# Regrouping the layer 1 attention block and splitting the last attention into three parts in a four-layer transformer kernel on eight Trainium2 cores

### What does this kernel compute?

```
x = x + L0_xattn(norm(x), ctx); x = x + L0_ffn(norm(x))      # cross attention; experts
x = x + L1_xattn(norm(x), ctx)                               # the block of this change
x = x + L1_ffn(norm(x))                                      # quantised, with maxima over all sequences
x = x + L2_xattn(norm(x), ctx); x = x + L2_ffn(norm(x))      # 16 heads of 64; small units
x = x + L3_xattn(norm(x), ctx, mask)                         # the last attention: 16 heads of 8
x = x + L3_ffn(norm(x))                                      # experts

def L1_xattn(x, context):
    z = self_attn(x);            x = layer_norm(x + z, ln1_g, ln1_b)
    z = cross_attn(x, context);  x = layer_norm(x + z, ln2_g, ln2_b)
    z = relu(x @ fc1_w + fc1_b) @ fc2_w + fc2_b
    return layer_norm(x + z, ln3_g, ln3_b)
# in both attentions of layer 1 a sequence's length is the number of nonzero energies of its first
# query row; keys at or behind it are hidden (self_attn also hides later keys)

def L3_xattn(q_input, kv_input, key_padding_mask):           # 16 heads, size 8
    sim = q k^T / sqrt(8); sim = where(mask, lowest, sim)
    return softmax(sim) v, joined over heads, @ W_O + b_O
```

### Which lines change?

In `layer_one_attention`: the energies and shares of the self attention are formed as 64 by 64 halves side by side, counting and hiding are done on all rows at once; the shift of the last norm is added by VectorE; normalisation leaves gain and shift to ScalarE, which applies them as it copies the turned rows out (`affine_rows`, `tail_rows`); `join` adds rows from the turned copy. In the loop the padding row is written by ScalarE (`padding`), the weighed output is scaled by ScalarE, `length` sums three one-column products, and the third bank's turn comes after it. The tail works in groups of 3, 3 and 2 tiles, of which the first runs inside the loop down to its hidden layer. SP loads this core's context at the end of this block, not in the next. The runs of `keep_busy` change. In `combine_heads` and `attend_sets` z is formed in token rows and needs no turning; weights and the first turned context of the last attention are loaded during `attend`; only the first set's keys are copied in `combine_heads`; the mask is scaled by ScalarE; the second sequence's keys are projected at the end of `combine_heads`, split by ScalarE and GpSimd before the loop, and its values projected in groups 0 and 1. The turned energies come in three parts of four products, in two bank pairs in turn.

The core of the diff:

```diff
-        sp.dma_start(own.gain, t["L1_xattn_ln1_g"].partition_broadcast(128)).then_inc(l2.self_in, 16)
+        sp.dma_start(own.gain, t["L1_xattn_ln1_g"].unsqueeze(1)).then_inc(l2.self_in, 16)
+        GROUPS = ((0, 3), (3, 6), (6, 8))
...
+                sp.wait_ge(e_ps, BANKS * PAIRS)
+                self.load_turned_context(sp, l2, 0)
+                sp.wait_ge(o_ps, PAIRS)
+                self.load_values_context(sp, l2, 0)
...
-                g.tensor_tensor(X[:, :, :], X[:, :, :], wide(gb[:, 1, 1, :], PAIRS), ALU.add).then_inc(xb_in, 1)
-                for k in range(2):
-                    g.wait_ge(done, 3 + 2 * k)
-                    g.tensor_tensor(XR[:, tiles(k), :], XN[:, tiles(k), :], wide(row[:, :], FOUR), ALU.add
-                                    ).then_inc(xr_in, 1)
...
+                def turned_shares(k):
+                    pe.wait_ge(p_done, k + 1)
+                    for j in range(FOUR):
+                        for p in (0, HALF):
+                            mm = pe.matmul(PS[p:p + HALF, TURNED[k], HALF * j:HALF * j + HALF],
+                                              EM[p:p + HALF, FOUR * k + j, :], ident[p:p + HALF, p:p + HALF],
+                                           start=True, stop=True)
+                    mm.then_inc(at_ps, 1)
...
-                    pe.matmul(PS[:, 3 * u, LEN_AT:LEN_AT + BANKS], self.pick[:, :], count[:, u, :], start=True, stop=True
-                              ).then_inc(len_ps, 1)
+                    for b in range(BANKS):
+                        mm = pe.matmul(PS[:, 3 * u, LEN_AT:LEN_AT + 1], self.pick[:, :], count[:, u, b:b + 1],
+                                       start=(b == 0), stop=(b == BANKS - 1))
+                    mm.then_inc(len_ps, 1)
...
+                for n in range(PAIRS):
+                    if n == FOUR:
+                        pe.wait_ge(qt_in, 4)
+                    energies(n, n % 2)
                     if n == 0:
                         head_turn(1)
                     if n == 1:
                         head_ask(1)
+                        self.keep_busy(pe, SIDE, 3)
+                    if n == 2:
+                        self.keep_busy(pe, SIDE, 6)
+                    if n == 5:
                         tail_turn(0)
+                    if n == 7:
+                        tail_hidden(0)
+                    if n >= 1:
+                        turned(n - 1, (n - 1) % 2, (0, 1))
+                    length(n, n % 2)
+                    if n >= 1:
+                        turned(n - 1, (n - 1) % 2, (2,))
+                    if n == 5:
+                        tail_join(0)
+                    if n == 7:
+                        tail_out(0)
                     if n >= 2:
                         weighed(n - 2, n % 2)
+                    if n == 6:
+                        tail_rows(0)
+                weighed(PAIRS - 2, 0)
                 tail_turn(1)
+                turned(PAIRS - 1, 1, range(BANKS))
                 tail_join(1)
-                self.keep_busy(pe, 2, 18)
+                weighed(PAIRS - 1, 1)
+                self.keep_busy(pe, 2, 2)
+                tail_turn(2)
                 tail_rows(1)
+                tail_join(2)
                 tail_hidden(1)
+                self.keep_busy(pe, 2, 2)
                 tail_out(1)
+                tail_rows(2)
+                self.keep_busy(pe, 2, 3)
+                tail_hidden(2)
+                self.keep_busy(pe, 2, 3)
+                tail_out(2)
                 self.keep_busy(pe, 2, 8)
...
-                self.keep_busy(pe, 2, 14)
+                self.keep_busy(pe, 2, 4)
...
+                def padding(n, u):
+                    act.wait_ge(len_in, n + 1)
+                    if n >= 1:
+                        act.wait_ge(top_in, n)
+                    act.activation(pad[:, :], kidx[:, :], ACT.Relu, bias=small[:, LENGTH, u:u + 1], scale=FAR
+                                   ).then_inc(pad_in, 1)
...
-                self.load_sets(sp, s)
-                self.remap_keys(sp, s, 0)
+                self.load_ones(sp, s)
+                self.remap_mask(sp, s, 0)
+                self.remap_keys(sp, s, 0, (0,))
...
-                g.tensor_scalar(s.maskb[:, :], s.maskf[:, :], s.some[:, 2:3], None, ALU.mult).then_inc(s.maskb_in, 1)
...
+                act.activation(s.maskb[:, :], s.maskf[:, :], ACT.Copy, scale=s.some[:, 2:3]).then_inc(s.maskb_in, 1)
...
-                self.keep_busy(pe, 6, 10)
+                pe.wait_ge(s.kl_in, BANKS)
+                for i in range(BANKS):
+                    self.project_keys(pe, s, 1, i, LATER_KEYS[i])
...
-        PLACES = (0, 2, 7, 0, 2, 7)
+        PLACES = (0, 3, 7, 0, 3, 7)
+        TURNS = (slice(1, 3), slice(4, 6))
+        QUARTER, PARTS = 4, 3
...
+                def turned(n, part):
+                    at = PARTS * n + part
+                    if part == 0:
+                        pe.wait_ge(m_in, n + 1)
+                    if at == 0:
+                        pe.wait_ge(kf_in, BANKS)
+                        pe.wait_ge(vh_in, 2 * BANKS)
+                    if at >= 2:
+                        pe.wait_ge(p_in, at - 1)
...
```

More of the change, by code:

```diff
@@ L1184, in energies, with turned @@
                         mm.then_inc(e_ps, 1)
-                def turned(n, u):
-                    for b in range(BANKS):
+                def turned(n, u, banks):
+                    for b in banks:
                         pe.wait_ge(p_in, BANKS * n + b + 1)
@@ new lines, in tail_hidden @@
+                def tail_hidden(g):
+                    act.wait_ge(h_ps, g + 1)
+                    act.activation(flat(QT, group(g)), part(TAIL[g], g), ACT.Relu, bias=cols[:, FC1B:FC1B + 1]
+                                   ).then_inc(h_in, 1)
+                act.wait_ge(kidx_in, 1)
+                act.wait_ge(w_in, 16 * 11)
+                for n in range(PAIRS):
+                    if n == 0:
+                        affine_rows(1)
+                    if n == 5:
+                        tail_turned(0)
+                    if n == 7:
+                        tail_hidden(0)
@@ L1362, in _ @@
+                tail_turned(1)
+                turned(PAIRS - 1, 1, range(BANKS))
+                weighed(PAIRS - 1)
+                tail_turned(2)
+                tail_rows(1)
+                tail_kept(1)
                 tail_hidden(1)
+                tail_rows(2)
+                tail_kept(2)
+                tail_hidden(2)
             @block.vector
@@ L2901, in one @@
                                   ).then_inc(den_ps, 1)
[L2902 to L2908 removed]
+                    if now:
+                        rows(n, 3)
                     if n == 0:
[L2910 removed]
+                        pe.wait_ge(kf_in, 1)
+                        self.project_values(pe, s3, 1, 1, LATER_VALUES[1])
```

932 lines of the change are left out of this document (441 added, 491 removed).

### What does the profiler show before the change?

One profiled execution on the slowest core, in us unless ns is written; L12 is line 12 of the kernel. 1 busy time (PEld: TensorE's weight loads), 2 busy tenths in 40 slices (PEclk: granted clock), 3 DMA queues, 4 the chain that ended last, 5 costly groups with the idle time before them and its releaser, 6 DMA issues. The chain is left out here.

```text
span 522.0 us, 10051 instructions; the slowest of 8 cores (514.0 to 522.0 us)
## 1 busy us (share of the span) xinstructions
PE 459.7 (88%) x3867; PEld 389.5 (75%) x3867; DVE 371.2 (71%) x961; ACT 255.3 (49%) x480; POOL 94.4 (18%) x127
## 2 busy tenths in 40 slices
PE   4989999999787899969697998799999969899884
PEld 4887879998574477768493787699999758677784
DVE  4359699986679878855374984888887556878346
ACT  3238778883322634630035862676455331555252
POOL 3034335510200000000002204053110233000010
PEclk9998999999889989989699999999999997999998
DMA  4032389994680879914021002294000372430000
GB/s 103 14 84 81 114 243 214 250 268 98 148 181 3 295 180 242 202 27 128 1 77 42 2 1 86 56 256 148 1 1 1 91 150 45 107 75 3 3 1 6
DMA packets 59886, 52.55 MB, mean 101 GB/s; under 512 B 8996, under 2 KB 53294, under 8 KB 59838
## 3 DMA queue, kind: packets, MB, share of 16 engines
q1 hardware_dynamic: 59306, 51.64, 40.8%
q10 hardware_dynamic: 532, 0.26, 0.2%
HBM read 47.04 MB, written 0.09 MB: 90 GB/s over the span
## 5 line engine op out<-in xcount | busy, mean ns | idle before, releaser
L116 PE MATMUL PS<-all_ident 128*128 128x128 f32 x578 | 79.3, 290 | 9.3 <-PEq L246 5.9
L116 PEld LDWEIGHTS PS<-all_ident 128*128 128x128 f32 x578 | 74.4, 204 | 12.3 <-issue 11.4
L889 DVE TENSOR_TENSOR l0f_hl<-l_P,l0f_hh 128x448 fp32r<-128x448 f32 x64 | 46.3, 773 | 6.7 <-ACT l0f_hh L832 6.1
L824 ACT ACTIVATE l_P<-PS,l_P 128x448 f32<-128x448 f32 x64 | 40.4, 641 | 13.1 <-PE PS L758 13.1
L2253 ACT CAST l2att_PT<-PS 125x512 fp32r<-125x512 f32 x42 | 21.9, 594 | 29.7 <-PE PS L2185 29.7
L3064 DVE TENSOR_REDUCE l3att_parts<-PS 112x1 f32<-112x500 f32 x48 | 30.2, 671 | 6.8 <-PE PS L2830 6.4
L832 ACT CAST l0f_hh<-l_P 128x448 fp32r<-128x448 f32 x64 | 34.6, 570 | 0.0
L2293 DVE TENSOR_REDUCE l2att_neg<-PS 128x1 f32<-128x1500 f32 x14 | 24.1, 1719 | 10.2 <-PE PS L2178 10.2
L2299 DVE TENSOR_TENSOR l2att_PT<-PS,l2att_PT 125x512 fp32r<-125x512 f32 x42 | 26.3, 681 | 2.4 <-ACT l2att_PT L2253 2.4
L1336 ACT ACTIVATE l_P<-l_P,l1a_small 128x500 f32<-128x500 f32 x24 | 16.8, 701 | 22.1 <-DVE l1a_small L1473 22.1
L773 PE MATMUL PS<-l0f_hh,l_experts 128*128 128x448 f32 x64 | 24.1, 377 | 1.2 <-DVE l0f_hl L889 1.2
(11 more groups left out here) (568 smaller groups left out, 1203.9 us busy)
## 6 DMA issues: line engine op xcount, KB each, us to landing
all_stock<-in_ctxT SPq DMA_DIRECT2D x12, 750.0 KB, 8.3
l0f_w<-in_L_ffn_W SPq DMA_DIRECT2D x16, 256.0 KB, 4.0
all_stock<-in_L_ffn_w SPq DMA_DIRECT2D x16, 256.0 KB
l_spare<-in_ctx SPq DMA_DIRECT2D x6, 672.0 KB
l0f_GB<-l0f_gates SPq DMA_DIRECT2D x8, 448.0 KB, 6.4
l_cT<-in_ctxT SPq DMA_DIRECT2D x4, 750.0 KB, 8.6
l_W<-in_ctx SPq DMA_DIRECT2D x4, 672.0 KB
l_QC<-in_ctxT SPq DMA_DIRECT2D x2, 750.0 KB, 11.3
```

What stands on the lines that cost most here:

```text
L116: pe.matmul(self.PS[:, bank, 0:128], self.ident[:, :], self.ident[:, :], start=True, stop=True)
L824: act.activation(hf[i % RING], PS[:, c, 0:HALF_TOK], ACT.Gelu, bias=b1[:, e, c:c + 1]).then_inc(h_in, 1)
L889: v.tensor_tensor(hl[:, half, c, :], hf[i % RING], hh[:, half, c, :], ALU.subtract).then_inc(hl_in, 1)
```

### How long did it take before?

| | us |
|---|---|
| median of 3 runs | 525.51 |
| lowest and highest | 523.36, 536.35 |
| the profiled execution, own time | 523.69 |
| its span (first to last instruction of the slowest core, core 3) | 522.0 |
| spans of the eight cores | 514.0 to 522.0 |
| busy, share of the span: PE, PEld, DVE, ACT, POOL | 88%, 75%, 71%, 49%, 18% |

### What did the forecast say?

Read by stage, TensorE bounds the layer 1 loop from pair 3; waits matter elsewhere. From 523.7 us, A to C -23.4, D -3.5, E -4.5, F -6.7 sum to -38.1; +3 allowance gives 488.6, rounded to 488.5, range 480 to 504.

### Did it help?

Change in run time: -5.9%.

The changed kernel took 493.33 us in the median of four runs (492.45 to 493.9), the kernel before 524.95 us; the ratio is 0.9406, with a 95% interval of 0.9375 to 0.9437. In some executions of any kernel the cores of one die run at a lower granted clock and the time is some per cent longer (one of the four of before, 536.35 us); the ratios compare the others. Forecast were 488.5 us, within 480 to 504. The profiled execution took 493.9 us with a span of 492.2 on its slowest core, core 2. Against the 523.69 us of the profiled execution of before that is 29.8 us less, where the sum of the parts had said 38.1, less an allowance of 3.

A forecast was written before the change was run, and what follows sets the result against it.

The forecast's parts named there:

- an allowance of 3: Whole kernel: +3 us added to the summed parts for handshakes of in-order queues and stretches at half clock.
- A: Layer 1 self attention up to energies(0): -4.2 us, bounds -2 and -6.
- B: Layer 1 loop over pairs, to the end of weighed(5): +1.6 us, period stays TensorE's, bounds -2 and +5.
- filler at pairs 1 and 2: Layer 1 loop: filling products should keep weighed(0) at full clock, -2.4 us, for 2 us of filler lying in waits.
- C: Tail of the layer 1 block, to the next block: -20.8 us, bounds -12 and -23.
- the walk through VectorE's norms: Layer 1 tail: VectorE nearly solid through the groups' norms, the last done at 243.75, block end at 243.8 instead of 267.3.
- D: Quantised feed-forward: context loaded early, so the cast no longer waits; -3.5 us, bounds 0 and -6.
- E: combine_heads: less bias copying and turning, SP done earlier; block ends 4.5 us earlier, bounds -2 and -5.
- F: attend_sets, the last attention: -6.7 us, groups at 4.9 against 5.75 us, bounds +1 and -9.
- ScalarE's split: Start of the last attention: ScalarE's work before the first turned part, estimated at 0.6 + 1.44 + 3 x 0.6 us.
- a rival with 0.05: Last attention: TensorE's clock falls to half, eight groups cost +26 us, about 515 us; chance 0.05.
- two waits in TensorE's order: Each last attention group: 0.3 us each, for the copied maxima and for the place of the next group's row 0.

The follow-up runs named there:

- one_length_product: Changed kernel, last attention's subtraction held back, order exchanged, early waits filled, plus layer 1's length as one three-column product and an extra VectorE sum: ratio 0.9239.
- layer1_unfilled: The changed kernel without the filling products of pairs 1 and 2 in the layer 1 loop and of its tail: ratio 0.9474.
- context_late: The changed kernel with the two context loads put back to the start of the quantised feed-forward: 496.95 us, ratio 0.947.
- split_held: The changed kernel with GpSimd's 128x1500 subtraction in the last attention held until VectorE has written group 0's maxima: 489.17 us, ratio 0.931.
- pause_filled: The changed kernel with 16 filling products on TensorE ahead of the last attention's first maxima: 493.45 us, ratio 0.9369.
- block3_only: The kernel before with only the new combine_heads and last attention, on the old layer 1 block: 519.98 us, ratio 0.9887.
- held_and_filled: The changed kernel with GpSimd's subtraction held back and 8 filling products ahead of the last attention's first maxima: ratio 0.9363.
- held_filled_swapped: The changed kernel with the subtraction held back, 8 filling products, and values(n-2) ahead of row 0 of the next group on TensorE: ratio 0.9324.

### Why was the prediction right, and where it was not?

**A and B.** Energies(0) came at 158.9 (said: 160.1), energies(3) at 180.2 (180.65), energies(5) at 195.2 (195.4), energies(7) at 212.5 (212.5), the end of weighed(5) at 222.2 (222.05). A was 1.6 us better, B 1.4 worse, and the sum right, which is in part luck. A's extra goes with the clock, for which the prediction had no term there: core 3 of before was at half clock for 3.4 us twice in its self attention. On cores whose clock stayed at 1.00 A takes 31.97 us before and 28.2 after at their best, a gain of 3.8 that fits the -4.2. B rests on the core too: the half clock at 182 to 187, which the new kernel was to win back, stood in before on cores 3 and 7 only (fourth maximum 23.0 and 23.1 us behind the first, 20.25 on the six others). One core's trace would not do.

The loop is TensorE's, shown by one_length_product: 0.44 us less on TensorE made the pair 0.44 shorter although VectorE got one more operation. The period was 7.46 where I had 7.35: the length came to 0.59 and not to 0.66, but the turn, now in two pieces, takes 0.98 + 0.61 = 1.59 us where it took 1.41 whole. That filler at pairs 1 and 2 keeps weighed(0) at full clock was right, and layer1_unfilled gives it its price: 3.0 to 3.3 us on five of eight cores.

**C.** -19.7 for -20.8: the walk through VectorE's norms held (the last passes end at 244.8, said 243.8). VectorE's last pass and not the filling ends the tail now, which the filling left out did not change. The old tail also had two stretches of half clock on core 3 (3.4 us from 231.5, 10.3 from 251.9), the new one has none; no run separates what the regrouping gave from what the clock gave.

**D and E.** -3.5 for -3.5: the wait is gone on every core. That the number fits is partly the core: before, this stage took 45.0 to 47.4 us over the cores, now 42.6 on all, and context_late has 43.4 to 46.9. E: -5.1 for -4.5: SP is off the end of the block, as said. No run takes E apart from F.

**F was wrong**: +1.0 for -6.7, and with it the allowance of 3 us was overrun. It has three parts: up to the first maxima -2.4 (said: -0.3), where the old stage had run at half clock; the seven steps +3.8 (said: -5.5; its own 4.9 against 5.75 gives -5.1); the end -0.4 (said: -0.9). Three terms of the steps failed. First, GpSimd's subtraction was counted as hidden work, "ScalarE's split" was the only part of the split that I priced, though the rows of before had shown the same thing elsewhere: the hiding operation of 1.84 us and combine_heads' operations of 2.09 us beside a busy GpSimd, which I had used for gains in A and E and not asked of what GpSimd newly does here. That is 2.3 us (split_held against pause_filled). Second, the pause that this makes, and the shorter waits around it, brought the clock down: 1.2 us on core 1, 4.8 on the slowest (steps of 22.99 us in sum where 15.86 hold without lock and at full clock, less 2.3). The prediction had this as a rival with 0.05, at half clock for the whole stage and 26 us; it came in part, for 17 us of time on the slowest core. Its ground against it, a clock of 1.00 there before, held only from 436 us on. Third, the period: 5.27 for 4.9, 2.2 us over the stage. Of its two waits in TensorE's order, named at 0.3 each, the one for the place of row 0 measured 0.41, the other next to nothing; but TensorE is busy for 4.8 us of a group, not 4.3. By the rows shown above the six row products take 1.9 us, not 1.35; the other pieces are as said. With the lock away, the waits filled and one exchange of order, the last attention does more than F had promised: its steps are 4.76 us, and attend_sets takes 54.3 to 54.4 us on all cores where it took 62.7 and 56.0 was forecast.

**The Trainium skill's rule on PSUM banks** ("TensorE: Matmul & The Clock Gate", section "A second HAM failure mode: psum-queue depth-cycling"), by which the clock should swing in the loops that cycle through them, did not decide here: with two bank pairs the clock stood at 1.00 in the steady groups, and with one pair, which cycles less and waits more, it fell over and over. What went ahead of each fall shown here was waiting.

**What stays open**: why of eight cores with the same program, and waits alike to 0.05 us, some stay at half clock for long and others briefly or not at all. In the last attention a fall of 6.8 us or more came on five of eight cores in the changed kernel, two in block3_only, three in split_held, one in pause_filled, four in held_and_filled, one in held_filled_swapped; none fell at all in the two kernels whose waits were filled. These counts are of one execution of each kernel.

### What carries over to other kernels?

When a change gives GpSimd a long operation on SBUF, look for VectorE's operations with two SBUF inputs that will fall beside it, however small: a subtraction on two columns took 2.4 us and held up TensorE behind it, and one wait that put GpSimd's start behind VectorE's removed this. Read the clock line and the stages of every core and not of one: half clock stood in other places on other cores of the same execution. A wait of TensorE costs twice where it can pull the clock down, and the price can fall due in the next block (layer1_unfilled); in a stage's first groups, where waits of 0.3 to 1.5 us stand close together, filling all of them held the clock where filling only the longest did not. And in an in-order queue, an instruction that waits 0.4 us ahead of 1.3 us of work that is ready is an exchange of two lines.

### What did the runs show of the hardware that was not expected?

The fall of the clock differs from core to core in one execution of one program: in the changed kernel the steps behind the same pause of VectorE were 4.75 and 5.28 us on core 1 and 5.84 and 6.95 on core 2. A filled pause of 3.7 us costs exactly the lock, 2.29 us (8.11 less 5.82), and an unfilled one 1.0 to 2.1 us more, at half clock, before anything else is late.
